# Down tiles in pairs behind each second pair of products, P5 ahead of P7, and one load of x moved from the sync engine's queue to GpSimd's, in an adaLN + 4-bit FFN kernel

## The chip, the cores and the metric

One core of one Trainium2 chip runs the kernel. The metric is the device time of one execution in microseconds (us).

## The reference

What is computed, cut to the core. `x` is [32, 64, 512] in fp32; the weights of the feed-forward part are 4-bit codes in int32 words with a scale for each block of 32, and the middle dimension is 4096.

```python
h = einsum('bct,bcd->bdt', x, cond_weights[itok])        # 2048 tokens of 512 after a reshape
gate = einsum('th,nh->tn', h, Wg); up = einsum('th,nh->tn', h, Wu)   # Wg, Wu: 4096 x 512
gelu = tanh(0.79788 * (gate + 0.044715 * gate ** 3)) * gate * 0.5 + gate * 0.5
out = x + einsum('tn,hn->th', gelu * up, Wd)             # Wd: 512 x 4096
```

## The kernel before

The four lines are worked off in 16 pairs of weight blocks (256 rows of the middle dimension each). A pair is used by two **units**, one for each half of the 2048 tokens, so there are 32 units, 0 to 31. Every fp32 product is made of three fp16 matmuls of 128x512 (high by high, high by low, low by high), on lines 1081 to 1083 in the helper `thrice`. Units 0 and 1 multiply directly. From unit 2 on, the gate and the up projection are each done with seven block products instead of eight, by a Strassen-Winograd scheme: P1 to P7, keys 1 to 7 in the code. A product of one kind (gate or up) is six matmuls. Behind them, the down projection of the unit before is done in eight tiles, `down(u - 1, 0)` to `down(u - 1, 7)`, of six matmuls each. So a unit from 2 on is 7 x 2 + 8 = 22 pieces of six matmuls; I call a piece a **slot** and write G6 for the gate product P6, U6 for the up product, d3 for down tile 3.

All engines run hand-written programs, in order, and wait for one another with counting semaphores. TensorE's order in a unit is the tuple `UNIT_ORDER`. What it waits for:

- PSUM bank pair V holds P1, P6, P7 and P4 one after the other, each accumulated on the last. After P1, P6 and P7, ScalarE copies the pair to SBUF (`keep_product`, L560). P6 waits for the copy of P1, P7 for the copy of P6, P4 for the copy of P7.
- P2 (pair X) and P5 (pair Z, on which P3 is accumulated) open banks that VectorE has read for the unit before. In unit 2 they wait for unit 1 instead: U2 for `inter(1, C22)`, U5 for `inter(1, C12)`. P3 waits for `sum_of(u, C22)`.
- The down tiles use two banks in turn, so d(k) waits until VectorE has added tile k-2 to `acc` (`add_down`, L871).

VectorE, in each unit, makes the sums C11, C22, C12 of a copied product and a bank (`sum_of`, L848), multiplies gelu by up (`inter`, L860), makes the low fp16 half (`inter_lo`, L865), adds the eight down tiles (L871), and prepares the weights of the next pair (`shift` L727, `mask` L735, `scale_units` L746, `turn` L772). In unit 2 it also forms four differences of the second half's operand, `difference_of(1, T1)` to `(1, T4)`, at L826, L829, L832 and L835. ScalarE makes the copies, gelu (L572 and L569), and high fp16 halves (`inter_hi` L581, `weights_hi` L529 to L541, `down_hi` L549 and L553, `hidden_hi` L519). GpSimd scales codes (L384), makes sums and low halves of weights (L400 to L432) and of operands (L443).

A quad of the result (C11, C21, C12, C22) is used by the down tiles of the next unit. The sums need: C11 products P2 and the copy of P1; C22 product P5 and the copy of P7; C12 product P3 and the copy of P6.

At the start, the gathered condition weights `mix` and the tokens `x` are multiplied (`hidden_tile`, L1065), 16 tiles in the order 4, 5, 0, 1, 6, 7, 2, 3, 8, ... Each `load_x` (L296) brings two tiles, 512 KB. All are issued by the sync engine (SP); eight of the condition weights come by single loads on SP and ScalarE (tiles 4 to 7), twelve tiles' by GpSimd's indirect DMAs (L372). Between the tiles stand two small matmuls for the largest weight scale, L1051 (needs the three maxima `w_max`, L877, of scales that SP loads on L335) and L1055.

Of the kernel before, what the change touches and what calls it, by code (L numbers as in the profile page):

```python
# [30 lines left out]
GATE, UP, DOWN = range(3)  # L31
# [20 lines left out]
C22, C11, C21, C12 = range(4)  # L52
# [3 lines left out]

UNIT_ORDER = ((GATE, 1), (UP, 1), 0, (GATE, 2), (UP, 2), 1, (GATE, 6), (UP, 6), 2, (GATE, 7), (UP, 7), 3,
              (GATE, 5), (UP, 5), 4, (GATE, 4), (UP, 4), 5, (GATE, 3), (UP, 3), 6, 7)  # L60
FIRST_ORDER = ((GATE, C11), "tile 0", (GATE, C21), "tile 1", (UP, C11), "turn", (UP, C21), "spread", (GATE, C12),
               (GATE, C22), (UP, C12), (UP, C22))
SECOND_ORDER = (0, 1, (GATE, C11), (GATE, C21), 2, (UP, C11), 3, (UP, C21), 4, (GATE, C12), 5, (GATE, C22), 6,
                (UP, C12), 7, (UP, C22))
PRODUCT = {key: n for n, key in enumerate(k for k in UNIT_ORDER if type(k) is tuple)}
FIRST_PRODUCT = {key: n for n, key in enumerate(k for k in FIRST_ORDER if type(k) is tuple)}
# [16 lines left out]
def build(nc, x, itok, cond_w, gate_q, gate_s, up_q, up_s, down_q, down_s, out):  # L83
# [14 lines left out]
    with ctx:  # L98
# [195 lines left out]
        def load_x(engine, k):  # L294
            tiles = slice(k * 2, k * 2 + 2)
            engine.dma_start(acc[:, tiles, :], x_tok[tiles].rearrange("t p h -> p t h")).then_inc(x_loaded[k], 16)  # L296
# [26 lines left out]
        @block.sync  # L323
        def _(sp):
            sp.dma_start(who_first[:, :], itok.rearrange("(o b) -> o b", o=1)).then_inc(who_first_loaded, 16)

            def load(i, kind):

                if i:
                    sp.wait_ge(shift_done, 6 * (i - 1) + 2 * kind + 2)  # L330
                    sp.wait_ge(scale_done, 3 * (i - 1) + kind + 1)
                load_packed(nc.sync, i, kind)

            def load_scales(kind):
                sp.dma_start(all_scales[:, kind, 0:SCALES],  # L335
                             (gate_s, up_s, down_s)[kind].rearrange("(p n) k -> p (n k)", p=P)
                             ).then_inc(scales_loaded[kind], 16)

            load_x(nc.sync, 2)
            sp.wait_ge(who_first_held, 1)  # L340
            for b in (8, 10):
                load_mix(sp, nc.sync, b)
            load_x(nc.sync, 0)
            load_scales(GATE)
            load_scales(UP)
            load_scales(DOWN)
            load_x(nc.sync, 3)
            load_x(nc.sync, 1)
            load_packed(nc.sync, 0, GATE)
            load_x(nc.sync, 4)  # L350
            load_packed(nc.sync, 0, UP)
            for k in (5, 6, 7):
                load_x(nc.sync, k)
            load_packed(nc.sync, 0, DOWN)
            for i in range(1, PAIRS):
                for kind in (GATE, UP, DOWN):
                    load(i, kind)
            for t in range(TT):
                sp.wait_ge(acc_done, TILES * (UNITS - 2) + t + 1)
                sp.dma_start(out_tok[t], acc[:, t, :]).then_inc(stored, 16)  # L360
            sp.wait_ge(stored, 16 * TT)

        @block.gpsimd
        def _(pool):
# [2 lines left out]
                               channel_multiplier=1).then_inc(chan_made, 1)  # L367
            pool.wait_ge(chan_made, 2)
            nc.gpsimd.iota(behind[:, :], [[1, P]], base=0, channel_multiplier=-1).then_inc(behind_made, 1)

            def gather(t, gathered):
                pool.indirect_dma_start(  # L372
# [129 lines left out]
        def _(act):  # L502
# [41 lines left out]
            def down_hi(i, c):  # L544
                act.wait_ge(w_col_done, piece(i, DOWN, c) + 1)
                if i >= 2:
                    act.wait_ge(tile_done, TILES * 2 * (i - 1))
                to = (slice(None), i % 2, 0, slice(None), slice(c * 256, (c + 1) * 256))
                nc.scalar.activation(  # L549
                    w_down[to].rearrange("p k (b r) -> p k b r", r=R),  # L550
                    col(i, DOWN, c).rearrange("p (b k r) -> p k b r", k=2, r=R), ACT.Copy).then_inc(w_hi_done, 1)
                act.wait_ge(w_hi_done, half(i, DOWN, c + 1))
                nc.scalar.activation(w_down[:, i % 2, 2, :, c * 256:(c + 1) * 256], w_down[to], ACT.Copy,  # L553
                                     scale=1.0 / LO_UP).then_inc(w_small_done, 1)

            def keep_product(u, n):
                act.wait_ge(product_done, product(u, UP, n))

                act.wait_ge(inter_lo_done, quad(u - 1, {1: C11, 6: C12, 7: C22}[n]))
                nc.scalar.activation(part[:, :, KEPT_AT[n], :], both_banks(n), ACT.Copy).then_inc(kept_done, 1)  # L560
# [90 lines left out]
            for u in range(2, UNITS):  # L651
                i = u // 2 + 1
                more = i < PAIRS
                even = u % 2 == 0
                keep_product(u, 1)
                if u == 2:
                    down_hi(1, 0)
                gelu(u, C11)
                if u == 2:
                    down_hi(1, 1)  # L660
                if u == 3:
                    weights_hi(i, GATE, 3)
                if more and not even:
                    weights_hi(i, UP, 1)
                keep_product(u, 6)
                inter_hi(u, C11)
                if more and not even:
                    weights_hi(i, UP, 2)
                keep_product(u, 7)
                if u == 2:  # L670
                    hidden_hi(1, T1)
                    hidden_hi(1, T2)
                if more and even:
                    weights_hi(i, GATE, 1)
                elif more:
                    weights_hi(i, UP, 3)
                gelu(u, C22)
                if u == 2:
                    hidden_hi(1, T3)
                    hidden_hi(1, T4)  # L680
                inter_hi(u, C22)
                gelu(u, C21)
                if more and even:
                    weights_hi(i, GATE, 2)
                elif more:
                    down_hi(i, 0)
                inter_hi(u, C21)
                gelu(u, C12)
                if more and even and u > 2:
                    weights_hi(i, GATE, 3)  # L690
                elif more and not even:
                    down_hi(i, 1)
                inter_hi(u, C12)

        @block.vector
        def _(dve):
# [281 lines left out]
            for u in range(2, UNITS):  # L978
                i = u // 2 + 1
                more = i < PAIRS  # L980
                even = u % 2 == 0
                add_down(u - 1, 0)
                if u == 2:
                    difference_of(1, T2)
                if more and even:
# [3 lines left out]
                if u == 2:  # L989
                    turn(1, DOWN, 0)  # L990
                sum_of(u, C11)
                add_down(u - 1, 1)
                if u == 2:
                    turn(1, DOWN, 1)
# [5 lines left out]
                if more and even:  # L1000
                    mask(i, GATE)
                    scale_units(i, GATE)
                elif more:
                    turn(i, UP, 1)
                add_down(u - 1, 2)
                inter_lo(u, C11)
                if u == 2:
                    difference_of(1, T4)
                if more and even:
# [212 lines left out]
```

## Time and profile before

| | |
|---|---|
| time, median of 3 runs | 968.74 us (968.3 to 969.22) |
| time of the profiled execution | 968.65 us |
| its span, first to last instruction | 966.9 us |
| PE (TensorE) busy | 954.9 us, 99%, 4518 matmuls |
| VectorE (DVE) busy | 740.6 us, 77% |
| ScalarE (ACT) busy | 376.0 us, 39% |
| GpSimd (POOL) busy | 419.0 us, 43% |

The busy time of PE counts overlapped matmuls once. A 128x512 matmul shows a duration of 0.38 us but a new one starts each 0.216 us, so a full PE is told by the distance of starts, not by the 0.38.

### The profile page before, as it was taken

The page shows a single profiled execution, that of the slowest core. Times are in us where ns is not written, and L with a number is a line of the kernel's source. Part 1 is how long each engine was busy: PE and PEld are TensorE (multiplying, and loading weights), DVE is VectorE, ACT ScalarE, POOL GpSimd, SP SyncE. Part 2 cuts the span into 40 slices and gives each one's busy share as a digit, 9 for nine tenths or more (in the row PEclk, how much of TensorE's full clock was granted, in tenths as well). Part 3 has the DMA queues.
Part 4 walks back from the last instruction along what each step waited for, and adds up shares of the span by engine and source line. Part 5 has one row for each costly group of instructions (what it writes and reads, how often), then busy time and mean ns, then how long its engine had stood idle before and what let it go on. Part 6 is the DMA issues. An engine that isn't in the chain of part 4 may idle for free.

```text
span 966.9 us, 12596 instructions
## 1 busy us (share of the span) xinstructions
PE 954.9 (99%) x4518; PEld 445.9 (46%) x4518; DVE 740.6 (77%) x950; ACT 376.0 (39%) x542; POOL 419.0 (43%) x369
## 2 busy tenths in 40 slices
PE   7999899999999999999999999999999999999998
PEld 7744344444444444444444444444444444444443
DVE  4979987777868778686877868687776868778546
ACT  2572443343334334343433333444333343433321
POOL 5468683452616344261534527144351724536000
PEclk9999999999999999999999999999999999999999
DMA  7501101110100111011011101101110010100013
GB/s 197 103 12 17 20 13 18 18 12 12 24 12 13 16 21 13 12 21 15 13 12 23 14 12 17 20 13 12 17 19 12 13 24 13 12 1 0 1 44 131
DMA packets 143216, 23.90 MB, mean 25 GB/s; under 512 B 138482, under 2 KB 138482, under 8 KB 143154
## 3 DMA queue, kind: packets, MB, share of 16 engines
q1 hardware_dynamic: 142290, 22.60, 13.3%
q8 instruction: 36, 0.59, 0.2%
q0 software_dynamic: 384, 0.39, 0.2%
q14 instruction: 26, 0.21, 0.1%
q10 hardware_dynamic: 480, 0.10, 0.1%
HBM read 18.87 MB, written 4.19 MB: 24 GB/s over the span
## 4 chain that ended last, share of the span: by engine, by line
PE 92%; DVE 2%; ACT 2%; issue 2%; DMA 1%; SPq 0%; DVEq 0%; ACTq 0%
PE bank L1081 30%; PE bank L1082 30%; PE bank L1083 30%; PE bank L1065 2%; DMA acc<-x 1%; DVE acc L871 1%; DVE shifted L727 0%; ACT hidden L519 0%; ACT split L581 0%; DVE w_col L772 0%; ACT hidden L522 0%; ACT hidden L512 0%; DVE part L860 0%; ACT part L560 0%; DVE h_full L835 0%
## 5 line engine op out<-in xcount | busy, mean ns | idle before, releaser
L1081 PE MATMUL bank<-hidden,w_hi 128*128 128x512 f16 x888 | 337.6, 380 | 2.8 <-ACT part L560 2.5
L1082 PE MATMUL bank<-hidden,w_hi 128*128 128x512 f16 x888 | 337.5, 380 | 0.0
L1083 PE MATMUL bank<-hidden,w_lo 128*128 128x512 f16 x888 | 337.3, 380 | 0.0
L871 DVE SCALAR_TENSOR_TENSOR acc<-bank,down_unit,acc 128x512 f32<-128x512 f32 x256 | 189.6, 741 | 83.6 <-PE bank L1083 82.3
L1081 PE MATMUL bank<-w_down,split 128*128 128x512 f16 x512 | 194.0, 379 | 0.0
L1082 PE MATMUL bank<-w_down,split 128*128 128x512 f16 x512 | 194.0, 379 | 0.0
L1083 PE MATMUL bank<-w_down,split 128*128 128x512 f16 x512 | 194.0, 379 | 0.0
L572 ACT ACTIVATE part<-part,gate_unit 128x512 f32<-128x512 f32 x90 | 64.7, 719 | 240.7 <-DVE part L848 240.7
L1081 PEld LDWEIGHTS bank<-hidden,w_hi 128*128 128x128 f16 x888 | 87.0, 98 | 114.6 <-ACT part L560 12.0
L1083 PEld LDWEIGHTS bank<-hidden,w_lo 128*128 128x128 f16 x888 | 87.1, 98 | 105.4 <-issue 1.1
L848 DVE TENSOR_TENSOR part<-bank,part 128x1024 f32<-128x1024 f32 x90 | 109.1, 1213 | 34.2 <-PE bank L1083 32.8
L1082 PEld LDWEIGHTS bank<-hidden,w_hi 128*128 128x128 f16 x888 | 87.1, 98 | 101.0 <-issue 0.8
L384 POOL TENSOR_TENSOR w_row<-codes,scale_now 128x512 f32<-128x512 f16 x92 | 97.7, 1081 | 80.6 <-DVE scale_now L746 80.6
L560 ACT ACTIVATE part<-bank 128x1024 f32<-128x1024 f32 x90 | 91.6, 1018 | 104.1 <-PE bank L1083 104.1
L400 POOL TENSOR_TENSOR w_sum<-w_col 128x256 f32<-128x256 f32 x30 | 28.1, 937 | 204.5 <-DVE w_col L772 204.3
L865 DVE SCALAR_TENSOR_TENSOR split<-split,part 128x512 f16<-128x512 f16 x96 | 88.9, 926 | 35.0 <-ACT split L581 34.5
L772 DVE STREAM_TRANSPOSE w_col<-w_row 128x512 f32<-128x512 f32 x96 | 92.8, 969 | 12.1 <-POOL w_row L384 11.9
L432 POOL TENSOR_TENSOR w_down<-w_col,w_down 128x512 f16<-128x512 f32 x32 | 36.9, 1154 | 135.9 <-ACT w_down L549 135.9
L424 POOL TENSOR_TENSOR w_lo<-w_sum,w_hi 128x1024 f16<-128x1024 f32 x30 | 72.0, 2400 | 33.9 <-ACT w_hi L529 33.8
L860 DVE SCALAR_TENSOR_TENSOR part<-part,inter_unit 128x512 f32<-128x512 f32 x90 | 74.7, 829 | 15.0 <-ACT part L572 9.5
L1081 PEld LDWEIGHTS bank<-w_down,split 128*128 128x128 f16 x512 | 50.1, 98 | 60.7 <-issue 0.3
L1083 PEld LDWEIGHTS bank<-w_down,split 128*128 128x128 f16 x512 | 50.1, 98 | 60.4
(98 smaller groups left out, 808.9 us busy)
## 6 DMA issues: line engine op xcount, KB each, us to landing
acc<-x SPq DMA_DIRECT2D x8, 512.0 KB, 5.0
packed<-L_ffn_gate_W_packed SPq DMA_DIRECT2D x64, 64.0 KB
packed<-L_ffn_up_W_packed SPq DMA_DIRECT2D x64, 64.0 KB, 2.0
packed<-L_ffn_down_W_packed SPq DMA_DIRECT2D x64, 64.0 KB, 2.3
out<-acc SPq DMA_DIRECT2D x16, 256.0 KB, 2.0
scales<-L_ffn_gate_scales SPq DMA_DIRECT2D x64, 4.0 KB
scales<-L_ffn_up_scales SPq DMA_DIRECT2D x64, 4.0 KB, 2.0
scales<-L_ffn_down_scales SPq DMA_DIRECT2D x64, 4.0 KB, 2.2
```

The source lines that it names most:

```text
L384: nc.gpsimd.tensor_tensor(w_row[:, c, :].rearrange("p (b i t) -> p t b i", t=2, i=HP), codes[:, :, c * 256:(c + 1) * 256].bitcast(F16).rea ...
L424: nc.gpsimd.tensor_tensor(lo[:, S1:S4 + 1], w_sum[:, :], hi[:, S1:S4 + 1], ALU.subtract).then_inc(w_lo_done, 1)
L560: nc.scalar.activation(part[:, :, KEPT_AT[n], :], both_banks(n), ACT.Copy).then_inc(kept_done, 1)
L572: nc.scalar.activation(part[:, GATE, QUAD_AT[q], :], part[:, GATE, QUAD_AT[q], :], ACT.Gelu_apprx_tanh, scale=unit).then_inc(gelu_done, 1)
L772: nc.vector.transpose(to, source).then_inc(w_col_done, 1)
L848: nc.vector.tensor_tensor(whole, both_banks(n), whole, ALU.add).then_inc(sum_done, 1)
L860: nc.vector.scalar_tensor_tensor(gate, gate, unit, up, ALU.mult, ALU.mult).then_inc(inter_done, 1)
L865: nc.vector.scalar_tensor_tensor(split[:, 1, u % 2, q, :], split[:, 0, u % 2, q, :], -LO_UP, source, ALU.mult, ALU.add).then_inc(inter_lo_ ...
L871: nc.vector.scalar_tensor_tensor(tile, down_bank(k), down_unit[:, u % 2:u % 2 + 1], tile, ALU.mult, ALU.add).then_inc(acc_done, 1)
L1081: nc.tensor.matmul(ps, a_hi, b_hi, start=(opens and n == 0), stop=False, skip_group_check=True)
L1082: nc.tensor.matmul(ps, a_hi, b_lo, start=False, stop=False, skip_group_check=True)
L1083: made = nc.tensor.matmul(ps, a_lo, b_hi_for_lo, start=False, stop=(n == len(terms) - 1), skip_group_check=True)
```

## The change

Four edits:

1. `UNIT_ORDER`: G1 U1 d0 G2 U2 d1 G6 U6 d2 G7 U7 d3 G5 U5 d4 G4 U4 d5 G3 U3 d6 d7 becomes G1 U1 G2 U2 d0 d1 G6 U6 G5 U5 d2 d3 G7 U7 d4 d5 G4 U4 G3 U3 d6 d7.
2. VectorE adds tile 0 behind the sum C11 instead of ahead of it, and tile 2 behind `inter_lo(u, C11)` instead of ahead of it.
3. ScalarE, in unit 2 only, copies P6 straight after P1; gelu C11 and the two `down_hi(1, ..)` come behind.
4. The load of x's tiles 0 and 1 is issued by GpSimd ahead of its gathers, no more by SP.

```diff
-UNIT_ORDER = ((GATE, 1), (UP, 1), 0, (GATE, 2), (UP, 2), 1, (GATE, 6), (UP, 6), 2, (GATE, 7), (UP, 7), 3,
-              (GATE, 5), (UP, 5), 4, (GATE, 4), (UP, 4), 5, (GATE, 3), (UP, 3), 6, 7)
+UNIT_ORDER = ((GATE, 1), (UP, 1), (GATE, 2), (UP, 2), 0, 1, (GATE, 6), (UP, 6), (GATE, 5), (UP, 5), 2, 3,
+              (GATE, 7), (UP, 7), 4, 5, (GATE, 4), (UP, 4), (GATE, 3), (UP, 3), 6, 7)
...
             for b in (8, 10):
                 load_mix(sp, nc.sync, b)
-            load_x(nc.sync, 0)
             load_scales(GATE)
...
             nc.gpsimd.iota(behind[:, :], [[1, P]], base=0, channel_multiplier=-1).then_inc(behind_made, 1)
+            load_x(nc.gpsimd, 0)
...
                 keep_product(u, 1)
                 if u == 2:
-                    down_hi(1, 0)
+                    keep_product(u, 6)
                 gelu(u, C11)
                 if u == 2:
-                    down_hi(1, 1)
+                    down_hi(1, 0)
...
-                keep_product(u, 6)
+                if u > 2:
+                    keep_product(u, 6)
                 inter_hi(u, C11)
+                if u == 2:
+                    down_hi(1, 1)
...
-                add_down(u - 1, 0)
                 if u == 2:
                     difference_of(1, T2)
...
                 sum_of(u, C11)
+                add_down(u - 1, 0)
                 add_down(u - 1, 1)
...
+                inter_lo(u, C11)
                 add_down(u - 1, 2)
-                inter_lo(u, C11)
```

ScalarE at the start of unit 2, the rows of before (-) and of the change (+). L560 is the copy of a product, L572 gelu C11, L549 and L553 `down_hi`, L581 `inter_hi(2, C11)`:

```order
 L581 ACTIVATE split<-part 128x512 x2
-L560 ACTIVATE part<-bank 128x2x512
-L549 ACTIVATE w_down<-w_col 128x2x256
-L553 ACTIVATE w_down<-w_down 128x2x256
-L572 ACTIVATE part<-part,gate_unit 128x512
-L549 ACTIVATE w_down<-w_col 128x2x256
-L553 ACTIVATE w_down<-w_down 128x2x256
-L560 ACTIVATE part<-bank 128x2x512
-L581 ACTIVATE split<-part 128x512
+L560 ACTIVATE part<-bank 128x2x512 x2
+L572 ACTIVATE part<-part,gate_unit 128x512
```

The copy of P6 now stands directly behind that of P1, and gelu C11 behind both.

VectorE at the start of unit 2, before (L829 is `difference_of(1, T2)`, L832 the third, L848 the sum C11, L871 the additions of down tiles):

```order
L871 SCALAR_TENSOR_TENSOR acc<-bank,down_unit,acc 128x512
L829 TENSOR_TENSOR h_full<-hidden,h_full 128x2x512
L727 TENSOR_SCALAR shifted<-packed 128x512
L772 STREAM_TRANSPOSE w_col<-w_row 128x512
L848 TENSOR_TENSOR part<-bank,part 128x2x512
L871 SCALAR_TENSOR_TENSOR acc<-bank,down_unit,acc 128x512
L772 STREAM_TRANSPOSE w_col<-w_row 128x512
L727 TENSOR_SCALAR shifted<-packed 128x512
L860 SCALAR_TENSOR_TENSOR part<-part,inter_unit 128x512
L832 SCALAR_TENSOR_TENSOR h_full<-hidden,h_negative,h_full 128x2x512
```

The same place in the changed kernel, whose lines are numbered three higher here:

```order
L832 TENSOR_TENSOR h_full<-hidden,h_full 128x2x512
L730 TENSOR_SCALAR shifted<-packed 128x512
L775 STREAM_TRANSPOSE w_col<-w_row 128x512
L851 TENSOR_TENSOR part<-bank,part 128x2x512
L874 SCALAR_TENSOR_TENSOR acc<-bank,down_unit,acc 128x512 x2
L775 STREAM_TRANSPOSE w_col<-w_row 128x512
L730 TENSOR_SCALAR shifted<-packed 128x512
L863 SCALAR_TENSOR_TENSOR part<-part,inter_unit 128x512
L835 SCALAR_TENSOR_TENSOR h_full<-hidden,h_negative,h_full 128x2x512
```

The addition that stood first is now one of two behind the sum; from `inter` on the rows are the same but for tile 2 and `inter_lo`, which change places.

## Rows read from the trace of the kernel before

**Rows 1.** Windows: stretch, length, busy us (instructions) by engine, PEclk, DMA
```profile
110.04:963.30 853.26, 853.25 (x3954) 384.55 (x3954) 652.61 (x825) 326.44 (x471) 351.34 (x312) 1.00 0.11 18
```

**Rows 2.** Waits of PE over the span: us in total, times, longest
```profile
PE bank L1081 <- ACT part L560: 2.5, 1, 2.5
...
PE bank L1065 <- DMA acc<-x: 0.5, 1, 0.5
PE bank L1051 <- DVE w_max L877: 0.4, 1, 0.4
```

**Rows 3.** Chain that ended last, in the first 50 us: start, us, what
```profile
7.39 7.60 DMA acc<-x
15.04 2.13 PE bank L1065 x16
...
36.64 0.43 PE bank L1082
...
43.43 0.22 PE bank L1082
```

**Rows 4.** Timeline of PE at the start: start, us, engine, line, operation
```profile
5.57 7.95 PE L1065 MATMUL bank<-split,acc 64*128 64x64 f32 x64 [2.58 <-DMA split<-L_cond_weights]
13.95 0.59 PE L1051 MATMUL bank<-identity,w_max 128*3 128x128 f32 x2 [0.42 <-DVE w_max L877]
```

**Rows 5.** Timelines of SP, GpSimd and VectorE in the same stretch
```profile
5.04 0.80 SPq L296 DMA_DIRECT2D acc<-x  x1
...
3.77 1.12 POOL L372 DMA_INDIRECT split<-L_cond_weights,row  x1 [2.27 <-DVE row L707]
...
13.20 0.69 DVE L877 TENSOR_REDUCE w_max<-hidden 128x1 f32<-128x513 f32 x1 [0.53 <-issue]
```

**Rows 6.** A window of 2 us at the start; last column is GB/s of DMA
```profile
4.00:6.00 2.00, 0.43 (x4) 0.46 (x5) 0.00 (x0) 0.00 (x0) 1.70 (x2) 1.00 0.21 56
```

**Rows 7.** Timelines of PE, then ACT, around the start of unit 2
```profile
100.91 0.38 PE L1081 MATMUL bank<-hidden,w_hi 128*128 128x512 f16 x1
...
106.61 0.71 ACT L572 ACTIVATE part<-part,gate_unit 128x512 f32<-128x512 f32 x1
...
108.99 1.01 ACT L560 ACTIVATE part<-bank 128x1024 f32<-128x1024 f32 x1
```

**Rows 8.** Timeline of VectorE in unit 2
```profile
100.10 0.73 DVE L860 SCALAR_TENSOR_TENSOR part<-part,inter_unit,bank 128x512 f32<-128x512 f32 x1
...
103.21 1.21 DVE L829 TENSOR_TENSOR h_full<-hidden,h_full 128x1024 f32<-128x1024 f32 x1
...
107.99 0.74 DVE L860 SCALAR_TENSOR_TENSOR part<-part,inter_unit 128x512 f32<-128x512 f32 x1
108.65 2.17 DVE L832 SCALAR_TENSOR_TENSOR h_full<-hidden,h_negative,h_full 128x1024 f32<-128x1024 f32 x1
...
113.23 2.08 DVE L835 SCALAR_TENSOR_TENSOR h_full<-hidden,h_factor,h_full 128x1024 f32<-128x1024 f32 x1
...
115.56 0.74 DVE L871 SCALAR_TENSOR_TENSOR acc<-bank,down_unit,acc 128x512 f32<-128x512 f32 x1
116.73 1.22 DVE L848 TENSOR_TENSOR part<-bank,part 128x1024 f32<-128x1024 f32 x1 [0.43 <-PE bank L1083]
...
124.54 0.74 DVE L871 SCALAR_TENSOR_TENSOR acc<-bank,down_unit,acc 128x512 f32<-128x512 f32 x1
```

**Rows 9.** Timeline of GpSimd in unit 2
```profile
108.50 1.24 POOL L432 TENSOR_TENSOR w_down<-w_col,w_down 128x512 f16<-128x512 f32 x1 [1.22 <-ACT w_down L549]
```

**Rows 10.** Timelines of PE, ACT and VectorE in unit 10, a later even unit
```profile
341.86 0.38 PE L1081 MATMUL bank<-hidden,w_hi 128*128 128x512 f16 x1
...
336.88 1.02 ACT L560 ACTIVATE part<-bank 128x1024 f32<-128x1024 f32 x1 [1.90 <-PE bank L1083]
...
344.65 1.23 DVE L848 TENSOR_TENSOR part<-bank,part 128x1024 f32<-128x1024 f32 x1 [1.84 <-PE bank L1083]
...
351.11 0.74 DVE L871 SCALAR_TENSOR_TENSOR acc<-bank,down_unit,acc 128x512 f32<-128x512 f32 x1
```

## The prediction

> **What bounds the kernel now.** I start from the stretch in which most of the time lies. From 110.04 to 963.30 us PE issues 3954 matmuls in 853.26 us [rows 1]. That is 0.2158 us from start to start, and PE shows no idle time there. A piece of six matmuls, a slot, is 1.295 us, and a unit is 22 slots, 28.49 us. So 30 units run at TensorE's own pace, and no edit of order can make them faster: it can only add a wait. The work on PE is the same in both kernels. What can be won lies ahead of 110 us, in PE's waits [rows 2]: one of 2.5 us for ScalarE's copy (L560), and at the start 0.5 us for a load of x and 0.4 us for the scale maxima. By the chain of work that ended last, the load of x that was issued at 7.39 landed at 14.99 and released PE at 15.04 [rows 3]; PE is the chain from there to 53 us. So there are three places to read: the start, unit 2, and the steady units, where slack must outlive the new order.
>
> **The start (edit 4).** PE had its first 64 tile matmuls done at 13.52, waited for the maxima until 13.95, and began the fifth tile at 15.04 [rows 3, 4]. SP spent 0.84 us (5.04 to 5.88, 0.80 of it shown) on the issue that goes away [rows 5]; so the scales and the next load of x, all behind it, are issued 0.84 us earlier. Moreover the 512 KB of tiles 0 and 1 would be asked for by GpSimd, which has nothing to do until 3.77, and so fall into a stretch where the DMA engines move 56 GB/s [rows 5, 6]. The last maximum ends at 13.89 [rows 5]; 0.84 earlier is 13.05, ahead of PE. The load that landed at 14.99 lands at 14.15 or earlier. The most that PE can gain is from 15.04 to 13.52 + 0.5 for the L1051 pair = 14.0, that is 1.0 us; the least is 0. I take 0.9 us. Then one bound: the first 128x512 matmuls are 0.43 us apart, those at 43 us 0.22 [rows 3], TensorE at its lower and its upper level. If the step up keeps its instant while the work comes 0.9 us sooner, one or two more matmuls fall on the lower level, at 0.21 each. I leave it out of the sum as small, and keep it in the range. From 53 to 95 us VectorE and ScalarE run behind PE's results there, so they move with it. **Term: -0.9 us.**
>
> **Unit 2 (edits 1 to 3), in the clock of before.** The unit starts at 95.3. A wait of 0.45 ahead of U1 (for weights' low half) stays.
> - U2 moves from slot 4 to slot 3, from 100.91 [rows 7] to 99.62. But it needs `inter(1, C22)`, which ends at 100.10 + 0.73 = 100.83 [rows 8]. Before, that was hidden to within 0.1 us; now PE waits 1.28 us. From then d0 starts at 102.2, G6 at 104.8, U6 ends at 107.4, U5 at 110.0, d3 at 112.6, U7 at 115.15; d4 would start there, d5 at 116.45.
> - The 2.66 us stall at G7 is gone: the copy of P6 starts at 107.6, ends at 108.6 (it was 108.99 + 1.01 = 110.0 [rows 7]), and G7 comes at 112.6.
> - What is queued behind that copy now is gelu C11: 108.5 to 109.2 instead of 106.61 [rows 7]. VectorE's `inter(2, C11)` waits for it: 109.2 instead of 107.99 [rows 8]. The work from there to the start of add 3 is the same list (tile 2 and `inter_lo` only change places): 115.56 - 107.99 = 7.57 us [rows 8]. So add 3 is from 116.8 to 117.5, and d5, which wants its bank at 116.45, waits 1.1 us.
> - The sum C22 follows at 117.5 instead of 116.73, 0.75 later. With the same list behind it, add 5 ends at 124.54 + 0.74 + 0.75 = 126.05 [rows 8]. d7 is due 6 slots behind d5: 117.6 + 7.8 = 125.4. It waits 0.7 us.
>
> Together 1.28 + 1.1 + 0.7 = 3.1 us of new waits for 2.66 removed. **Term: +0.45 us.** The stall does not vanish, it is cut in three, because in this unit VectorE is what is late. The bounds: if the d5 and d7 waits don't come, the term is 1.28 - 2.66 = -1.4; if VectorE loses another 1.0 us by the new neighbours of its operations, it is +1.5.
>
> VectorE's durations here hang on GpSimd. The third difference took 2.17 us, its sibling at L829 1.21 [rows 8]. The GpSimd operation that began at 108.50 ended at 109.74 [rows 9], and 108.65 + 2.17 = 110.82 is 1.1 us behind that end. So I read it as waiting for GpSimd's end, then 1.1 us of work. In the new order `down_hi(1, 0)` ends at 109.7, GpSimd's L432 starts at 109.8 and the third difference wants to start at 109.9: again behind it. Hence I keep 2.17 in the sum. The Trainium skill, SBUF — State Buffer, section SBUF: two separate sides, says that the port pair which the two engines share is held for a whole instruction, and that the one which starts second waits; by that rule 0.1 us of order decides whether the third difference takes 2.2 or 1.2. The trace agrees with the rule.
>
> **The steady units.** In most places the new order gives more room. G7 stood one slot behind U6, and the copy at 336.88 + 1.02 = 337.90 was just in time for 337.98; now four slots lie between. Less room is where a copy of P7 comes late: U7 ends at slot 14 instead of 11. Its copy then ends at 14 x 1.295 + 0.21 + 1.02 = 19.36 us into the unit. P4 waits for it at slot 16, 20.7: 1.3 us of room. The sum C22 used to start at 344.65 [rows 10], 18.33 into unit 10 (whose G5, slot 12, started at 341.86, so G1 at 341.86 - 12 x 1.295 = 326.32), and now starts at 19.40, 1.07 later. Behind it VectorE comes, without a break that this could fill, to add 5, which ended at 351.11 + 0.74 = 351.85 [rows 10], 25.53 in. Now 26.60; d7 is due at slot 21, 27.19. The room is 0.55 us, less 0.05 for the signal. In odd units there is more, since the two transposes of `turn` are not between them. Tile 2 is done at slot 11, 14.24 us, and added by 15.2 (0.2 for the signal, 0.74 for the addition); d4 is due at 18.1. Tile 0 is done at slot 5, 6.5 us, and added behind the sum C11, which in unit 10 takes it to about 8.6; d2 is due at 12.95. So I cost the 29 later units at nothing; the cover is half a microsecond at one place, and without it each even unit pays. **Term: 0.**
>
> **The end.** In unit 31 the last result that d0 of the final eight tiles needs follows U4, which now ends at slot 18, 23.3 us, and takes an L860, an L871, ScalarE's L581 and an L865, some 0.7 us each: 26.1, with 28.5 due. So the tail stays.
>
> **The sum.** The profiled execution took 968.65 us; -0.9 + 0.45 = -0.45. The median of the runs is 0.09 above it, so I predict 968.74 - 0.45 = 968.3 us. Its own range: 967.2 to 969.3.
>
> **Rivals.**
> - *A, as summed*: 968.3. Chance 0.58.
> - *B, the load through GpSimd gains nothing.* Its issue could take GpSimd beyond 3.77 us (the indirect issue of 32 KB took 1.12 [rows 5], and this one moves 512 KB), delay the gathers, and so PE's tile 0. The start term is then 0 and the time 969.2; for it speaks that no direct load from this engine is in the trace. Chance 0.13. The Trainium skill, DMA: Bandwidth & Descriptors, section SWDGE vs HWDGE vs iDMA, says that GpSimd's descriptors are made in software and can be held up by VectorE; no run here shows it, and VectorE does little in that stretch.
> - *C, VectorE is on time in unit 2.* If its third and fourth differences miss GpSimd's operations, they take 1.2 us each instead of 2.17 and 2.08 [rows 8]: 1.85 us back, and the d5 and d7 waits (1.8) are gone. 968.3 - 1.8 = 966.5. Chance 0.10.
> - *D, slower: the even units stall at d7.* There are 13 even units with a next pair's weights to prepare (4 to 28). If the stretch from the sum C22 to the end of add 5 grows by more than 0.5 us, each us above costs 13. With one more operation blocked by GpSimd (0.75 us more) it is 13 x 0.25 = 3.3: 971.6. It passes +0.2% of the kernel when the stretch is 0.7 longer. For it: the room is less than one such block; against it: GpSimd's work there starts behind VectorE's transposes and moves with them. Chance 0.12.
> - The other 0.07 are a start that gains more or loses, spread on both sides.
>
> **How the numbers follow.** A measurement of this kernel tells about 0.2%, 1.94 us, from no change: 966.8 to 970.7. A and B lie within. C lies just below (0.08 of its 0.10), D above. Faster 0.11, same 0.77, slower 0.12. The range for 8 in 10 runs from C's 966.4 to 969.9, above B, and leaves out D and the ends.
>
> **What the profile after would show.** PE's fifth tile at about 14.1 instead of 15.04; the wait of 2.5 us on L560 gone from PE's list, and in its place waits for VectorE: L860 1.2 to 1.3 us (U2), and L871 twice, 1.1 and 0.7 us. The third unit starts at about 126.4. No wait of PE behind 130 us. B would leave 15.0 or later at the fifth tile. C would show no L871 waits and unit 3 at 124.7 or so. D would show a dozen equal waits for L871, one in each even unit; that would make the prediction wrong most of all.

## The result: slower by 0.15%

| | before | changed |
|---|---|---|
| median of 20 runs each, us | 968.42 (966.8 to 969.32) | 969.75 (968.86 to 970.39) |
| ratio | | 1.0015, 95% interval 1.0008 to 1.0021 |
| span of the profiled execution, us | 966.9 | 967.7 |
| start of unit 2, of unit 3, us | 95.29, 126.89 | 94.94, 127.75 |
| unit 2 takes, us | 31.60 | 32.81 |

I had forecast 0.45 us less; it is 1.3 us more. The sign is wrong. The time lies 0.45 us above the range of the sum itself (967.2 to 969.3) and 0.15 us inside the wider one for 8 in 10 (up to 969.9).

The waits of PE over the span of the changed kernel (us in total, times, longest), the answer to [rows 2]. Its lines below the edits are numbered three higher: L1084 is the L1081 of before, L874 the L871, L863 the L860.

```profile
PE bank L1068 <- DMA split<-L_cond_weights: 4.1, 1, 4.1
...
PE bank L1084 <- DVE acc L874: 2.2, 2, 1.7
PE bank L1084 <- DVE part L863: 1.1, 1, 1.1
```

ScalarE's copy is gone from the list, as forecast, and VectorE stands there with three waits. The first row is one that I had not foreseen: in the kernel before it was 2.6 us.

The start. Timeline of PE, then of GpSimd, then a window of 2 us (last column GB/s), of the changed kernel:

```profile
7.18 7.73 PE L1068 MATMUL bank<-split,acc 64*128 64x64 f32 x64 [4.06 <-DMA split<-L_cond_weights]
...
15.36 2.13 PE L1068 MATMUL bank<-split,acc 64*128 64x64 f32 x16
...
1.46 0.92 POOL L296 DMA_DIRECT2D acc<-x  x1
3.90 0.99 POOL L372 DMA_INDIRECT split<-L_cond_weights,row  x1 [1.53 <-DVE row L710]
...
4.00:6.00 2.00, 0.00 (x0) 0.00 (x0) 0.03 (x1) 0.00 (x0) 1.70 (x2) 1.00 0.92 277
```

The load of x went out at 1.46 and filled the empty stretch: 277 GB/s instead of 56 [rows 6]. GpSimd was done with it at 2.38, and its first gather then waited for VectorE's row until 3.90 (3.77 before). But PE's first tile came at 7.18 instead of 5.57 [rows 4]: the condition weights of that tile, asked for from 3.3 us instead of 3.1, landed 1.6 us later. The two waits that I meant to save did go (the L1054 pair follows the 64 tile matmuls at once), and yet the fifth tile is at 15.36, later than the 15.04 of before [rows 3].

Unit 2. Timeline of PE, only the rows with a wait (in brackets):

```profile
96.71 0.38 PE L1084 MATMUL bank<-hidden,w_hi 128*128 128x512 f16 x1 [0.31 <-POOL w_lo L411]
...
100.57 0.39 PE L1084 MATMUL bank<-hidden,w_hi 128*128 128x512 f16 x1 [1.11 <-DVE part L863]
...
117.98 0.39 PE L1084 MATMUL bank<-w_down,split 128*128 128x512 f16 x1 [1.65 <-DVE acc L874]
...
126.44 0.39 PE L1084 MATMUL bank<-w_down,split 128*128 128x512 f16 x1 [0.51 <-DVE acc L874]
```

The bracket counts from the modelled end of the matmul before. From start to start, less the 0.216 of a full PE, the three new waits are 1.27 us (U2; the matmul before started at 99.08), 1.81 (d5; 115.95) and 0.68 (d7; 125.55). Forecast were 1.28, 1.1 and 0.7.

Timeline of VectorE in unit 2, first three rows of the kernel before, then the changed kernel, then GpSimd in it. L738 is `mask`, L868 `inter_lo`, L838 the fourth difference, L730 `shift` (L735, L865, L835, L727 before):

```profile
110.74 0.68 DVE L735 TENSOR_SCALAR codes<-shifted 128x1024 uint16<-128x1024 uint16 x1
...
112.15 1.16 DVE L865 SCALAR_TENSOR_TENSOR split<-split,part 128x512 f16<-128x512 f16 x1
...
115.23 0.41 DVE L727 TENSOR_SCALAR shifted<-packed 128x512 int32<-128x512 int32 x1
```

```profile
108.92 0.75 DVE L863 SCALAR_TENSOR_TENSOR part<-part,inter_unit 128x512 f32<-128x512 f32 x1 [1.18 <-ACT part L572]
109.59 2.18 DVE L835 SCALAR_TENSOR_TENSOR h_full<-hidden,h_negative,h_full 128x1024 f32<-128x1024 f32 x1
111.69 1.63 DVE L738 TENSOR_SCALAR codes<-shifted 128x1024 uint16<-128x1024 uint16 x1
...
113.39 0.68 DVE L868 SCALAR_TENSOR_TENSOR split<-split,part 128x512 f16<-128x512 f16 x1
...
114.65 1.42 DVE L838 SCALAR_TENSOR_TENSOR h_full<-hidden,h_factor,h_full 128x1024 f32<-128x1024 f32 x1
115.99 1.28 DVE L730 TENSOR_SCALAR shifted<-packed 128x512 int32<-128x512 int32 x1
117.19 0.74 DVE L874 SCALAR_TENSOR_TENSOR acc<-bank,down_unit,acc 128x512 f32<-128x512 f32 x1
...
109.48 1.20 POOL L432 TENSOR_TENSOR w_down<-w_col,w_down 128x512 f16<-128x512 f32 x1 [7.74 <-ACT w_down L549]
111.19 1.59 POOL L432 TENSOR_TENSOR w_down<-w_col,w_down 128x512 f16<-128x512 f32 x1 [0.50 <-ACT w_down L549]
113.61 3.38 POOL L384 TENSOR_TENSOR w_row<-codes,scale_now 128x512 f32<-128x512 f16 x2 [0.84 <-DVE scale_now L749]
```

From `inter(2, C11)` at 108.92 to add 3 at 117.19 it is 8.27 us, against 7.57 before [rows 8]. The list of operations is the same, but four of them meet other work of GpSimd. `mask` now meets GpSimd's second L432, which runs to 112.78, and takes 1.63 us where it took 0.68. `shift` ends 0.28 us behind the L384 pair, at 117.27, and takes 1.28 instead of 0.41. Against that `inter_lo` takes 0.68 instead of 1.16, and the fourth difference 1.42 instead of 2.08. Together that is 0.7 us more.

The steady units. A window from 130 to 964 us, then VectorE in unit 10, the answers to [rows 1] and [rows 10]:

```profile
130.00:964.00 834.00, 834.00 (x3866) 378.08 (x3865) 624.74 (x806) 317.23 (x459) 347.74 (x303) 1.00 0.11 18
...
346.63 1.23 DVE L851 TENSOR_TENSOR part<-bank,part 128x1024 f32<-128x1024 f32 x1 [2.97 <-ACT part L560]
...
353.09 0.74 DVE L874 SCALAR_TENSOR_TENSOR acc<-bank,down_unit,acc 128x512 f32<-128x512 f32 x1
```

834 us by 3866 matmuls is 0.2157 us again. Unit 10 starts at 327.18 here, so the sum C22 begins 19.45 in and add 5 ends 26.65 in (forecast 19.40 and 26.60), with d7 due at 27.19. The half microsecond of room is there, and since every unit from 3 on takes 28.49 us, no later unit ran out of it.

### The profile page after: what moved, and what is told of

It reads as the page before. It is cut to its first block, busy times and chain, and to the rows that moved or that the text cites. A ratio compares the mean times of both kernels' runs of the same rounds, so it can differ in the third digit from the quotient of the medians.

```text
span 967.7 us, 12596 instructions
## 1 busy us (share of the span) xinstructions
PE 954.3 (99%) x4518; PEld 447.8 (46%) x4518; DVE 731.2 (76%) x950; ACT 375.9 (39%) x542; POOL 431.8 (45%) x370
## 4 chain that ended last, share of the span: by engine, by line
PE 92%; DVE 3%; ACT 2%; issue 2%; DMA 1%; SPq 0%; DVEq 0%
PE bank L1084 30%; PE bank L1085 29%; PE bank L1086 29%; PE bank L1068 3%; DVE acc L874 1%; ACT hidden L519 1%; DVE shifted L730 0%; ACT split L581 0%; DVE h_full L835 0%; DMA split<-L_cond_weights 0%; DVE h_full L838 0%; DVE codes L738 0%; DVE part L863 0%; ACT hidden L522 0%; ACT hidden L512 0%
## 5 line engine op out<-in xcount | busy, mean ns | idle before, releaser
L1084 PE MATMUL bank<-hidden,w_hi 128*128 128x512 f16 x888 | 337.3, 380 | 1.4 <-DVE part L863 1.1
L874 DVE SCALAR_TENSOR_TENSOR acc<-bank,down_unit,acc 128x512 f32<-128x512 f32 x256 | 187.1, 740 | 41.4 <-PE bank L1086 41.2
L1084 PE MATMUL bank<-w_down,split 128*128 128x512 f16 x512 | 194.1, 379 | 2.2 <-DVE acc L874 2.2
L560 ACT ACTIVATE part<-bank 128x1024 f32<-128x1024 f32 x90 | 91.4, 1015 | 197.2 <-PE bank L1086 197.2
L384 POOL TENSOR_TENSOR w_row<-codes,scale_now 128x512 f32<-128x512 f16 x92 | 110.7, 1223 | 75.5 <-DVE scale_now L749 75.5
L868 DVE SCALAR_TENSOR_TENSOR split<-split,part 128x512 f16<-128x512 f16 x96 | 104.4, 1087 | 47.7 <-ACT split L581 47.1
L1084 PEld LDWEIGHTS bank<-hidden,w_hi 128*128 128x128 f16 x888 | 87.0, 98 | 107.3 <-DVE part L863 2.4
L572 ACT ACTIVATE part<-part,gate_unit 128x512 f32<-128x512 f32 x90 | 64.7, 719 | 171.3 <-DVE part L851 171.3
L400 POOL TENSOR_TENSOR w_sum<-w_col 128x256 f32<-128x256 f32 x30 | 32.7, 1089 | 204.3 <-DVE w_col L775 204.1
L424 POOL TENSOR_TENSOR w_lo<-w_sum,w_hi 128x1024 f16<-128x1024 f32 x30 | 65.9, 2196 | 67.9 <-ACT w_hi L529 67.9
L863 DVE SCALAR_TENSOR_TENSOR part<-part,inter_unit 128x512 f32<-128x512 f32 x90 | 79.1, 879 | 14.6 <-ACT part L572 10.7
L432 POOL TENSOR_TENSOR w_down<-w_col,w_down 128x512 f16<-128x512 f32 x32 | 37.3, 1168 | 98.9 <-ACT w_down L549 98.9
L581 ACT ACTIVATE split<-part 128x512 f16<-128x512 f32 x96 | 59.9, 624 | 50.7 <-DVE part L863 50.6
L1084 PEld LDWEIGHTS bank<-w_down,split 128*128 128x128 f16 x512 | 50.1, 98 | 63.7 <-DVE acc L874 3.4
```

Source lines behind the costliest of these rows:

```text
L384: nc.gpsimd.tensor_tensor(w_row[:, c, :].rearrange("p (b i t) -> p t b i", t=2, i=HP), codes[:, :, c * 256:(c + 1) * 256].bitcast(F16).rea ...
L424: nc.gpsimd.tensor_tensor(lo[:, S1:S4 + 1], w_sum[:, :], hi[:, S1:S4 + 1], ALU.subtract).then_inc(w_lo_done, 1)
L572: nc.scalar.activation(part[:, GATE, QUAD_AT[q], :], part[:, GATE, QUAD_AT[q], :], ACT.Gelu_apprx_tanh, scale=unit).then_inc(gelu_done, 1)
L863: nc.vector.scalar_tensor_tensor(gate, gate, unit, up, ALU.mult, ALU.mult).then_inc(inter_done, 1)
L868: nc.vector.scalar_tensor_tensor(split[:, 1, u % 2, q, :], split[:, 0, u % 2, q, :], -LO_UP, source, ALU.mult, ALU.add).then_inc(inter_lo_ ...
L874: nc.vector.scalar_tensor_tensor(tile, down_bank(k), down_unit[:, u % 2:u % 2 + 1], tile, ALU.mult, ALU.add).then_inc(acc_done, 1)
```

## Experiments

Twelve runs. Ratios are to the kernel before, beside which each was run. Three theories are in play. **S**: what runs ahead of the condition weights at the start holds them up. **U**, later **V**: in unit 2 PE waits for what stands ahead of an addition on VectorE. **K**: a long idle stretch of PE lets TensorE's clock fall.

### The two halves of the change

**e1_x_alone**: edit 4 alone.

```diff
-            load_x(nc.sync, 0)
...
+            load_x(nc.gpsimd, 0)
```

> The kernel before with edit 4 alone: tiles 0 and 1 of x are loaded by GpSimd's queue. Theory S (the 512 KB of this load now run ahead of the small condition-weight loads that tile 4 waits for, and hold them up): PE's first tile at 7.2 us instead of 5.57, the fifth at 15.4 instead of 15.04, so 0.3 us slower, the 2.66 us stall of unit 2 as before. Rival (the start costs nothing, all of the change's loss is in unit 2): 0.0 us.

968.71 against 968.26, ratio 1.0004 (0.9995 to 1.0012). First tile at 7.14, fifth at 15.32, as theory S has it. The interval holds no change, too, so the time alone would not decide it. The places of the tiles decide that they come later, but not what this costs: in the two profiles unit 2 starts at 95.32 with this load and at 95.29 before, and the point on the bound "as small", below, says why.

**e2_order_alone**: edits 1 to 3 alone, `load_x(nc.sync, 0)` as before.

> The changed kernel with edit 4 undone: x is loaded by SP again. Theory U (the new order in unit 2 costs by itself): the fifth tile at 15.04, then waits of PE of 1.3 us at U2, 1.8 us at d5 and 0.7 us at d7 in unit 2 for 2.66 removed: 1.1 us slower than before, and no wait in later units. Rival (the loss comes from the start, which makes VectorE late in unit 2): 0.0 to 0.3 us, with shorter waits at d5 and d7.

969.2 against 968.26, ratio 1.0008 (0.9999 to 1.0017). PE waits 1.28 us at U2, 1.81 at d5 and 0.68 at d7, and unit 2 takes 32.82 us. With the start of before, these are the same waits as in the changed kernel, so they are the order's own. The two halves, +0.45 and +0.94 in the medians, make about the 1.33 of the whole; the interval of each holds no change, too.

**e3_copy_alone**: edit 3 alone, TensorE's and VectorE's orders of before.

```diff
                 keep_product(u, 1)
                 if u == 2:
-                    down_hi(1, 0)
+                    keep_product(u, 6)
                 gelu(u, C11)
```

> The kernel before with edit 3 alone: in unit 2 ScalarE copies P6 straight after P1; all other orders are as before. Theory U (VectorE is what is late in unit 2, so a stall removed there comes back in part at the next tile that waits for VectorE): the 2.66 us stall is gone, d7 waits about 1.8 us for add 5, 0.8 us faster. Rival (the new place of gelu C11 behind the copy makes VectorE late whatever TensorE's order): new waits of 2.5 us or more, no gain.

970.24 against 968.26, ratio 1.0014 (1.0004 to 1.0025), from 967.2 to 971.31. The stall is gone, and the gain was expected; yet it is the slowest of the three. Timeline of PE around d7, then windows of the same run (length, busy us of PE, weight loads, VectorE, ScalarE and GpSimd, PEclk, DMA):

```profile
122.00 0.38 PE L1086 MATMUL bank<-w_down,split 128*128 128x512 f16 x1
125.41 0.50 PE L1084 MATMUL bank<-w_down,split 128*128 128x512 f16 x1 [3.03 <-DVE acc L874]
125.71 0.63 PE L1085 MATMUL bank<-w_down,split 128*128 128x512 f16 x1
126.14 0.63 PE L1086 MATMUL bank<-w_down,split 128*128 128x512 f16 x1
...
129.05 0.38 PE L1084 MATMUL bank<-hidden,w_hi 128*128 128x512 f16 x1
...
126.00:128.00 2.00, 2.00 (x6) 0.76 (x5) 2.00 (x3) 0.00 (x0) 2.00 (x4) 0.50 0.00 0
130.00:150.00 20.00, 20.00 (x95) 8.92 (x94) 16.71 (x20) 8.08 (x11) 15.64 (x14) 1.00 0.11 18
```

d7 waited 3.2 us for add 5 (1.8 expected), and the 2.66 us were more than given back. Behind that idle stretch the granted clock was 0.50, the lower level, until 129.0, and eight matmuls started 0.43 us apart. That is another 1.7 us. I had no theory for it; K is from here.

### The start

**e4_x_on_sp_early**: the kernel before, with the load of x ahead of the condition weights on SP itself.

```diff
             load_x(nc.sync, 2)
+            load_x(nc.sync, 0)
             sp.wait_ge(who_first_held, 1)
             for b in (8, 10):
                 load_mix(sp, nc.sync, b)
-            load_x(nc.sync, 0)
```

> The kernel before, but SP issues the load of tiles 0 and 1 of x straight behind that of tiles 4 and 5, ahead of its wait for the sample numbers and of the condition-weight loads; no DMA moves to GpSimd. Theory S (bytes ahead of the condition weights hold them up, whoever issues them): PE's first tile at 6.5 to 7.5 us, the fifth at 15.0 or later, 0 to 0.5 us slower. Rival (it is GpSimd's software path, or its queue, that held them up): first tile at 5.6, fifth at 14.1 us, 0.9 us faster.

969.42 against 968.26, ratio 1.0011 (1.0002 to 1.002). Timeline of SP, then of PE:

```profile
1.17 0.93 SPq L296 DMA_DIRECT2D acc<-x  x2
3.37 1.85 SPq L317 DMA_DIRECT2D split<-L_cond_weights  x2
...
7.38 7.73 PE L1065 MATMUL bank<-split,acc 64*128 64x64 f32 x64 [4.16 <-DMA split<-L_cond_weights]
```

The first tile is as late as through GpSimd (7.38 and 7.14), and the fifth begins at 15.56. So GpSimd's software path is not what costs; the 512 KB ahead are. The Trainium skill, DMA: Bandwidth & Descriptors, section Issuing engines are not separate DMA queues, says that DMAs of all issuing engines run on the same 16 DMA engines; the two runs agree with it. In this profile the clock fell as well, from 110.4 to 113.8 us, behind the 2.66 us stall of unit 2.

**g8_x_behind_gather**: the kernel before, with this load on GpSimd's queue behind its first gather.

```diff
                 gather(t, mix_gathered[t])
+                if t == 0:
+                    load_x(nc.gpsimd, 0)
```

> The kernel before with the load of x's tiles 0 and 1 on GpSimd's queue, but behind its first gather, so that its bytes run after the condition weights of tile 4. Theory S (it is the bytes ahead of those weights that cost): PE's first tile at 5.5 to 5.8 us again, tile 0 at most 0.5 us late, the fifth tile at 14.1 to 14.6, so 0.3 to 0.9 us faster than before. Rival (a load through GpSimd is slow in itself): tile 0 waits a microsecond or more, no gain.

968.2 against 968.53, ratio 0.9995 (0.9986 to 1.0004). Timeline of PE:

```profile
5.55 4.00 PE L1066 MATMUL bank<-split,acc 64*128 64x64 f32 x32 [2.53 <-DMA split<-L_cond_weights]
9.93 4.00 PE L1066 MATMUL bank<-split,acc 64*128 64x64 f32 x32 [0.39 <-DMA acc<-x]
```

The first tile is back at 5.55, tile 0 is 0.4 us late, the fifth tile at 14.38. The place of the load, not its queue, made the difference of 1.6 us. The gain of 0.3 us cannot be told from none. One more thing showed in all these runs: with the start's code unchanged the fifth tile began at 15.04, 14.97, 14.13, 13.85, 13.87, 14.43, 14.94, 14.98 and 15.01 us in nine profiled executions. The 15.04 that I had taken from one execution was the late end of a spread of 1.2 us, mean 14.6. Against that mean the change's 15.36 is 0.8 us late.

### Unit 2

**g5_d0_first**: the order alone, and in unit 2 only d0 stays ahead of G2.

```diff
+UNIT_2_ORDER = UNIT_ORDER[:2] + (0,) + UNIT_ORDER[2:4] + UNIT_ORDER[5:]
...
-                for what in UNIT_ORDER:
+                for what in UNIT_2_ORDER if u == 2 else UNIT_ORDER:
```

> The changed kernel with x loaded by SP again (as the run of the order alone), and in unit 2 alone down tile d0 back ahead of G2, so that U2 comes one slot later. Theory V (VectorE in unit 2 waits for gelu C11, which waits for the copy of P6, which waits for PE, so PE's wait at U2 is handed through to d5): the wait at U2 goes, gelu C11 and the work behind it come 1.2 us sooner, the waits at d5 and d7 stay near 1.8 and 0.7 us, 1.2 us faster than the order alone. Rival (VectorE is simply full, whatever PE does): the 1.3 us come back at d5, which waits 3.1 us; no gain.

967.46 against 968.53, ratio 0.9993 (0.9984 to 1.0002). Unit 2 takes 31.58 us instead of 32.82: 1.24 less, with the waits at d5 and d7 left at 1.82 and 0.67. PE reaches d5 1.2 us earlier and waits no longer there, so VectorE too is 1.2 us earlier. The wait at U2 was handed on through the copy of P6 and gelu C11, as theory V has it, and moving one tile takes it out.

**g6_t4_late**: the order alone, and the fourth difference of unit 2 behind add 5, with its operand halves later on ScalarE and GpSimd.

```diff
-                if u == 2:
-                    difference_of(1, T4)
...
                 add_down(u - 1, 5)
+                if u == 2:
+                    difference_of(1, T4)
```

> The order alone, and in unit 2 VectorE makes the fourth difference behind add 5 instead of ahead of add 3; ScalarE's and GpSimd's halves of the four differences come later to fit (ScalarE behind inter_hi C21, GpSimd behind its weight sums, two ahead of and two behind the scaling of the up weights). Theory V (what stands ahead of add 3 and add 5 on VectorE is what PE waits for in unit 2): the d5 wait falls from 1.8 to 0.4 us or less and the d7 wait to 0.3 or less, 2 us faster than the order alone, 1.2 faster than before. Rival (the operand halves, now 5 to 10 us later, come too late for unit 3): new waits of PE for GpSimd at P6 or P5 of unit 3 or for VectorE behind the up weights, and no gain.

968.58 against 968.53, ratio 1.0001 (0.9992 to 1.001). In unit 2 both waits are as good as gone: it takes 30.31 us, of which 1.28 is the wait at U2. Timeline of PE, the waits in unit 3 (L873 adds the down tiles in this file), then of VectorE and of GpSimd:

```profile
131.93 0.39 PE L1083 MATMUL bank<-w_down,split 128*128 128x512 f16 x1 [0.62 <-DVE acc L873]
...
153.67 0.39 PE L1083 MATMUL bank<-w_down,split 128*128 128x512 f16 x1 [0.85 <-DVE acc L873]
...
128.45 2.10 DVE L748 TENSOR_SCALAR scale_now<-scales,w_factor 128x32 f32<-128x32 f32 x1
...
125.68 4.83 POOL L443 TENSOR_TENSOR hidden<-h_full,hidden 128x1024 f16<-128x1024 f32 x2 [0.58 <-ACT hidden L521]
```

They came back: unit 3 takes 30.31 us, 1.8 more than its 28.49. Not the operands are late, as the rival had it, but the additions, since VectorE's `scale_units` and `inter` now meet GpSimd's later work (one `scale_units` of 2.10 us, 0.23 else, ends as the L443 pair does). Both theories were half right.

**g7_both**: g5 and g6 together.

> Both: d0 ahead of G2 in unit 2, and the fourth difference late. Theory V: no wait of PE above 0.5 us in unit 2, unit 2 takes 28.5 + 0.5 + at most 0.7 us, 2.0 to 2.5 us faster than the kernel before. Rival (the two gains are one and the same): as with the late difference alone.

966.97 against 968.53, ratio 0.999 (0.9981 to 0.9999). Unit 2 takes 29.00 us, as forecast, but unit 3 keeps g6's waits and takes 30.30: the sum is 0.8 less than the 60.09 of the kernel before, not 2.0 to 2.5. (The gain in the median is 1.6; theory K has the likely rest.)

**h2_adds_early**: as g7, with tile 5 added straight behind tile 4 in every unit, and tile 7 behind tile 6 in unit 2.

```diff
                 add_down(u - 1, 4)
+                add_down(u - 1, 5)
                 inter(u, C22)
...
                 inter(u, C21)
-                add_down(u - 1, 5)
```

> The run of both (d0 ahead of G2 and the fourth difference late), and VectorE adds down tile 5 straight behind tile 4 in every unit, ahead of inter C22, and in unit 2 tile 7 straight behind tile 6. Nothing is left out. Theory V: the waits of 0.8 us at d1 and 1.0 us at d7 in unit 3 go, and PE's waits behind 95 us come to 0.6 us or less in all; 1.5 us faster than the run of both, 3 us faster than the kernel before. Rival (VectorE is full in unit 3 as well, so the waits come at d2, U1 or P4 of unit 4): at most 0.5 us faster than the run of both.

966.74 against 968.12, ratio 0.9987 (0.9978 to 0.9996). Unit 3 falls to 28.98 us, as forecast, but PE now waits 0.8 us in unit 4 for ScalarE's copy, and unit 2 takes 29.21. From unit 2 to 31 it is 0.4 us less than g7, not 1.5: the size that the rival gave. Against the kernel before it is 1.4 us faster in the median, not 3.

**h3_all**: as h2, with the load of g8.

> As the run with the additions early, and the load of x's tiles 0 and 1 on GpSimd's queue behind its first gather. Both gains add: 0.3 us less than the run with the additions early, 3.3 us faster than the kernel before. If the start's gain is lost in the clock's step up or behind VectorE, it is the same as that run.

966.21 against 968.12, ratio 0.9979 (0.997 to 0.9988), the fastest of all: 0.2% under the kernel before, 0.4% under the changed one. That is 1.9 us faster than before, not 3.3. The 0.5 us to h2 (0.3 forecast) is less than these medians tell apart.

**h4_copy_and_add5**: e3, with tile 5 added straight behind tile 4, in TensorE's old order.

> The kernel before with edit 3 alone and tile 5 added straight behind tile 4: TensorE's old order, x on SP. Theory V: the 3.2 us wait of the copy alone at d7 was for add 5 behind the C22 chain, so it goes, and part of it comes back at the start of unit 3 (U1 and d0 need the C21 quad of unit 2, 0.5 to 1.5 us); no fall of the clock; 1 to 2 us faster than the kernel before. Rival (VectorE is simply full until 126 us): a wait of 2.5 us or more at the start of unit 3, no gain.

1006.0 against 968.12, ratio 1.0386 (1.0372 to 1.04): a miss by 40 us, on a mechanism that I had read only in unit 2. There the wait at d7 did go; at d0 of unit 3 PE waits 3.28 us, as the rival had it, and the clock falls behind it, from 129.5 to 133.0 us. But the most is lost later. Waits of PE over the span, then VectorE in unit 5:

```profile
PE bank L1084 <- DVE acc L874: 24.9, 29, 3.1
PE bank L1084 <- ACT part L560: 8.1, 13, 0.6
...
208.83 0.73 DVE L874 SCALAR_TENSOR_TENSOR acc<-bank,down_unit,acc 128x512 f32<-128x512 f32 x1
211.97 0.75 DVE L874 SCALAR_TENSOR_TENSOR acc<-bank,down_unit,acc 128x512 f32<-128x512 f32 x1 [2.40 <-PE bank L1086]
```

In the old order d5 ends at slot 18, and VectorE, in order, stood 2.4 us idle before it with the whole C22 chain queued behind. In the paired order d5 ends at slot 16, and with the same edit units 5 to 31 take 28.49 us each (h2). That is what the paired order is good for: it is not faster, but it lets VectorE add in pairs.

### The clock

**h1_stall_filled**: e3 with twelve matmuls ahead of d7 in unit 2, whose result nothing reads.

```diff
+                        if u == 2 and what == 7:
+                            for _ in range(12):
+                                nc.tensor.matmul(quad_bank(GATE, C11), w_hi[:, 1, GATE, A11, 0],
+                                                 hidden[:, 0, B11, 0, 0], start=True, stop=True)
                         down(u - 1, what)
```

> The copy alone (edit 3 on the kernel before), with 12 matmuls of 128x512 added ahead of d7 in unit 2, into a bank that nothing reads before it is opened again: 2.6 us of extra work in the place where PE stood idle for 3.2 us. Theory K (an idle stretch of PE of about 3 us lets TensorE's clock fall to the lower level for 3.4 us in most executions, which costs 1.7 us more): the wait at d7 is 0.6 us, no stretch at the lower level in unit 2, and although there is more work the median is 1.5 us or so below that of the copy alone, with the runs within 2 us of each other. Rival (the fall has another cause, such as the start of a transfer or chance): the same median as the copy alone, and falls of the clock as often.

968.26 against 968.12, ratio 1.0 (0.9991 to 1.0009), 967.71 to 969.4. More work, and 2.0 us less than e3's median. Timeline of PE, then the window that answers to e3's:

```profile
121.93 2.75 PE L1203 MATMUL bank<-hidden,w_hi 128*128 128x512 f16 x12
125.16 0.39 PE L1084 MATMUL bank<-w_down,split 128*128 128x512 f16 x1 [0.47 <-DVE acc L874]
...
126.00:128.00 2.00, 2.00 (x11) 0.91 (x10) 2.00 (x3) 0.00 (x0) 2.00 (x3) 1.00 0.00 0
```

The granted clock stays at 1.00, and d7 waits 0.63 us. So the idle stretch was what let the clock fall.

The record has more on this, since each execution comes with its mean granted clock, to three digits. A stretch of 3.4 us at 0.50 takes 0.002 off the mean of 967 us. (0.999 does not count: in the profile of before it comes from a fall at 965.7 us, behind PE's last matmul.)

| kernels | longest idle stretch of PE from unit 2 on, in the profile | executions at 0.998 or less |
|---|---|---|
| before, e1, e4, g8 | 2.66 us | 43 of 128 |
| e3, h4 | 3.2 and 3.28 us | 11 of 17 |
| changed, e2, g5, g6, g7, h1, h2, h3 | 1.82 us or less | 0 of 97 |

Of e3's twelve executions the three at 0.996 are the slowest (971.14 to 971.31) and the three at 1.00 the fastest (967.2 to 967.94). The mean does not tell where in an execution the fall was.

## Why the prediction was wrong

Point by point, by its own terms:

- **What bounds the kernel**: right. Only the stretch ahead of unit 3 moved; units 3 to 31 take 28.49 us each in both kernels.
- **The start, -0.9 us**: this step failed, in sign. It said that the 512 KB "fall into a stretch where the DMA engines move 56 GB/s" and took that stretch for free. It was not: tile 4's condition weights, 16 KB each, were in flight there, and PE's first tile hung on them. I had their row (2.58 us of wait at 5.57 in [rows 4]) and asked only what the next waits would gain. e1, e4 and g8 show it: 7.14 and 7.38 with these bytes ahead, 5.55 with them behind. In the profile the fifth tile came at +0.3 instead of -0.9; e1's median is +0.45, with an interval that holds zero. Rival B was right that nothing is gained, though its 969.2 is still 0.55 us short, and it had the wrong mechanism: GpSimd's issue took 0.92 us and was over 1.5 us ahead of the first gather.
- The same step rested on a single execution: 1.0 us was there to gain only in executions like the one profiled, 0.6 on average over nine.
- **The bound left out "as small"** is half of the start's term. PE works off the first 128x512 matmuls at 0.43 us until the clock steps up and at 0.216 from then on. In all fourteen profiles the start of unit 2 is 67.4 us plus half the start of the fifth tile plus half the instant of the step up, to 0.06 us. The 0.9 us would have been 0.45 with the step up at its place. By the same sum a fifth tile 0.8 us late costs 0.4, which is e1's median.
- **Unit 2, +0.45 us**: the mechanism was right, one size was off. In the profiles it is +1.21 (e2: +1.22). U2 and d7 came within 0.02 us of the forecast; d5 waits 1.81 instead of 1.1. The term was "the same list, 7.57 us". The list is the same, but its neighbours on GpSimd are not, and it took 8.27. I had worked out that meeting for the third difference (2.18 us: right) and not for `mask`, `inter_lo`, the fourth difference and `shift` behind it (+0.95, -0.48, -0.66 and +0.87 us). The size was inside my bound of 1.0 us for "new neighbours". The Trainium skill, SBUF — State Buffer, section SBUF: two separate sides, tells that the engine which starts second waits for the other's whole instruction, if VectorE's is in a two-port mode or has two inputs in SBUF. The row of `mask`, which has one input, agrees (0.54 us of work behind GpSimd's end at 112.78). Followed through the whole list the rule would have shown these meetings; that it gives their size is not shown.
- **The steady units, 0**: right, to 0.05 us. Rival D did not come.
- **The clock**: the bound that I left out of the sum concerned the step up at 36 to 41 us. In the profiles it came at 40.7 us before and 39.7 after. Half of that 1.04 us, less half of the fifth tile's 0.32, is why unit 2 starts 0.35 us earlier in the changed kernel although the fifth tile is later. Over the fourteen profiles the step up lies between 37.4 and 40.8 us, so it alone moves an execution by up to 1.7 us: more than any term of the sum. What I had not thought of is a fall in unit 2. In the profiles of e3, h4 and e4 it came behind idle stretches of 3.2, 3.28 and 2.66 us; behind the same 2.66 us it did not come in those of before, e1 and g8. The changed kernel has no wait over 1.81 us in unit 2, and none of its 20 executions shows a fall, where 30 of 95 of the kernel before do. So the new order took away a cost of before that I had not summed, and the loss of 1.33 us has this gain in it.
- Open: how large this gain is. The six kernels with the start of before and no long idle stretch (e2, g5, g6, g7, h1, h2) are 0.3 to 1.0 us faster in the median, against the kernel before, than their units 2 to 31 say; g5 is 1.07 us faster with units as long as before's. But against those executions of before in the same set that stand at 1.00, e2 is 1.2 us slower (its unit 2 says 1.22) and g5 still 0.7 faster (its unit 2 says 0). Medians of eleven executions don't settle it. It fits with this that the spread of before's runs is wider than that of the changed kernel (2.5 and 1.5 us).

With the start at +0.4 and unit 2 at +1.21 the terms give +1.6, and less 0.3 or more for the falls that are gone +1.3 or less; measured is +1.33, with an interval from +0.8 to +2.0. The two large terms are read from tiles and waits; how they share the 1.33 us of the median is an estimate.

## What to carry to other kernels

A stretch in which the DMA engines are little used is not free if something small and awaited is in flight there: before moving a large load forward, look at which landing the next engine hangs on, and place the load behind that. What is gained or lost ahead of the clock's step up reaches the time by half only (in the fourteen profiles here). When an operation keeps its list but moves in time, go through the whole list against the engine that its rows are seen to wait for, not only through the largest item. An addition in an in-order queue can be drawn forward only as far as the producer's slot: the same edit cost nothing in the later units of one TensorE order (h2) and about 36 us in the other (h4 against e3).

## What the runs showed of the hardware that I had not expected

An idle stretch of TensorE of 2.66 us (e4), 3.2 us (e3) and 3.28 us (h4) in the middle of dense work was followed by 3.4 us at the lower clock level, in some executions and not in others (a third of those with 2.66 us, two thirds of those with 3.2), at a price of about 1.7 us. Filling the stretch with twelve extra matmuls took it away and was 2.0 us faster in the median. In 97 executions of the eight kernels whose profiles have no such stretch over 1.82 us there was no fall. The step up at the start came between 37.4 and 40.8 us in fourteen profiles with nearly the same start. With the start's code unchanged, the fifth tile began up to 1.2 us apart in nine of them.
